# Later start, and a denser end, for the feed-forward loads of a fused Mamba and attention block

## The edit

The loads are the same, in the same order. Counting rows of C from 0, a late load used to follow each row from row 2 on; now one follows each row from row 5 to row 11, and two follow each row from row 12 on. The last late load is issued behind row 17 in place of row 19.

```diff
                     for n in range(STATE):
                         load_row(pair, n)
-                        if pair * STATE + n >= 2:
-                            for dst, src in itertools.islice(late, 1):
+                        if pair * STATE + n >= 5:
+                            for dst, src in itertools.islice(late, 1 if pair == 0 and n < 12 else 2):
                                 sp.dma_start(dst, src).then_inc(s_late, 16)
```

## The computation

```python
h = layernorm(x) * (1 + ca) + sa                 # x: 32 x 256 x 128
u, res = split(h @ W_in)
u = silu(conv1d(u))                              # 256 channels, 4 taps
delta_r, Bm, Cm = split(u @ W_x)                 # 64, 16, 16
delta = softplus(delta_r @ W_dt + b_dt)
for t in range(256):                             # 16 states per channel
    hs = exp(delta[t] * A) * hs + delta[t] * Bm[t] * u[t]
    y[t] = sum_n(hs[:, n] * Cm[t, n])
x = x + ga * (((y + u * D) * silu(res)) @ W_out)
h = layernorm(x) * (1 + cb) + sb
for l in range(2):                               # windowed attention, then gated feed-forward
    h = h + attn(h, wqkv[l], wo[l])
    n = layernorm(shift(h)) * lg[l] + lb[l]
    a, g = split(n @ w1[l] + b1[l])
    h = h + (a * gelu(g)) @ w2[l] + b2[l]
x = x + gb * h
```

## Baseline

| what | value |
|---|---|
| median of 3 runs, us | 342.51 |
| the profiled execution's own time, us | 344.07 |
| its span on the slowest core (core 1), us | 341.6 |
| spans of the 8 cores, us | 334.4 to 341.6 |
| busy share: TensorE, VectorE, ScalarE, GpSimd | 91%, 76%, 72%, 59% |
| core 1: issue of late load w1 of layer 0, at us | 27.90 |
| wqkv of layer 1 | 28.85 |
| w1 of layer 1 | 39.68 |
| wo | 42.01 |
| ln_g | 44.34 |
| the last of the 18 | 94.83 |

### One profiled run, no edit

One profiled execution on the slowest core, in us unless ns is written; L12 is line 12 of the kernel. 1 busy time (PEld: TensorE's weight loads), 2 busy tenths in 40 slices (PEclk: granted clock), 3 DMA queues, 4 the chain that ended last, 5 costly groups with the idle time before them and its releaser, 6 DMA issues.

```text
span 341.6 us, 11047 instructions; the slowest of 8 cores (334.4 to 341.6 us)
## 1 busy us (share of the span) xinstructions
PE 309.7 (91%) x4461; PEld 245.5 (72%) x4461; DVE 259.7 (76%) x457; ACT 246.5 (72%) x495; POOL 201.9 (59%) x241
## 2 busy tenths in 40 slices
PE   8899969999799899697899999999999999998984
PEld 6686756678688577465677787887778878786863
DVE  0557854497999789689899789798897988975622
ACT  2757860778477647378497979989889898896743
POOL 5029965789999999964757455365462762620000
PEclk9899998999999999899899999999999999999999
DMA  7925593142342232000000000000000000000000
GB/s 129 216 63 102 178 197 93 50 101 72 66 106 85 83 86 86 0 1 3 0 3 2 2 4 0 2 2 3 1 2 2 1 2 4 18 2 16 2 15 16
DMA packets 15330, 15.52 MB, mean 45 GB/s; under 512 B 5409, under 2 KB 10127, under 8 KB 15279
## 3 DMA queue, kind: packets, MB, share of 16 engines
q1 hardware_dynamic: 14679, 14.55, 16.9%
q0 software_dynamic: 304, 0.13, 0.5%
q10 hardware_dynamic: 296, 0.13, 0.1%
HBM read 14.35 MB, written 0.59 MB: 44 GB/s over the span
## 4 chain that ended last, share of the span: by engine, by line
PE 47%; issue 19%; ACT 14%; POOL 12%; DVE 7%; POOLq 0%; ACTq 0%; DVEq 0%
POOL hst L564 9%; PE bank L1879 7%; PE dbu L1919 5%; PE bank L2020 4%; PE dbu L1814 3%; ACT pr L984 3%; PE dbu L2104 3%; PE bank L2086 3%; PE bank L2039 3%; PE bank L1845 3%; PE bank L1688 3%; PE dbu L1981 2%; ACT vs L974 2%; ACT vs L975 2%; PE bank L2047 1%
## 5 line engine op out<-in xcount | busy, mean ns | idle before, releaser
L1276 DVE TENSOR_TENSOR_SCAN hst<-dA,dbu 128x1024 f32<-128x1024 f32 x32 | 71.7, 2274 | 20.5 <-PE dbu L1814 19.4
L564 POOL TENSOR_TENSOR hst<-hst,cs 128x1024 f32<-128x1024 f32 x30 | 74.3, 2501 | 8.3 <-DVE hst L1276 8.2
L608 POOL TENSOR_TENSOR rot_a<-rot_a,rot_b 128x512 f32<-128x512 f32 x32 | 40.6, 1283 | 20.7 <-DVE rot_b L1370 20.5
L984 ACT ACTIVATE pr<-dbu,nb,rn 128x128 f32<-128x128 f32 x128 | 48.1, 463 | 2.1 <-DVE nb L1397 1.2
L753 ACT ACTIVATE dA<-delta,a_neg 128x510 f32<-128x510 f32 x64 | 41.5, 709 | 9.4 <-DVE hst L1276 8.1
L1879 PE MATMUL bank<-wqkv,hT 128*128 128x512 f32 x144 | 45.2, 431 | 2.8 <-DVE rot_b L1370 1.5
L1845 PE MATMUL bank<-ident,hst 128*128 128x128 f32 x256 | 34.4, 282 | 6.5 <-issue 3.9
L1845 PEld LDWEIGHTS bank<-ident,hst 128*128 128x128 f32 x256 | 28.7, 144 | 11.0 <-issue 6.1
L1879 PEld LDWEIGHTS bank<-wqkv,hT 128*128 128x128 f32 x144 | 25.3, 192 | 8.1 <-ACT hT L927 1.9
L935 ACT ACTIVATE sqk<-bank 128x512 f32<-128x512 f32 x32 | 19.3, 603 | 11.9 <-PE bank L1879 11.6
L1365 DVE TENSOR_TENSOR rot_a<-bank,tables 128x512 f32<-128x512 f32 x32 | 21.9, 686 | 4.8 <-ACT sqk L935 4.6
(11 more groups left out here) (204 smaller groups left out, 699.0 us busy)
## 6 DMA issues: line engine op xcount, KB each, us to landing
cs<-c_scratch SPq DMA_DIRECT2D x32, 256.0 KB, 3.5
wqkv_whole<-in_wqkv SPq DMA_DIRECT2D x2, 768.0 KB, 7.0
w_whole<-in_w SPq DMA_DIRECT2D x2, 341.0 KB
w_conv<-in_conv_w SPq DMA_DIRECT2D x1, 512.0 KB, 9.7
wo<-in_wo SPq DMA_DIRECT2D x1, 512.0 KB
out<-so SPq DMA_DIRECT2D x4, 128.0 KB, 1.8
xin<-in_x SPq DMA_DIRECT2D x2, 128.0 KB, 3.3
w_in<-in_W_in SPq DMA_DIRECT2D x1, 256.0 KB, 6.1
```

Of the source, the lines that this page charges most:

```text
L564: pool.tensor_tensor(tile, tile, seqs(cs[g % ROWS][:, :]).unsqueeze(2).broadcast_to([128, 2, HALVES, SEQ]), ALU.mult).then_inc(hc_done, 1)
L608: pool.tensor_tensor(rot_a[t][:, c, :], rot_a[t][:, c, :], rot_b[t][:, c, :], ALU.add).then_inc(add_done, 1)
L984: last = act.activation(pr[hp][:, k, :], sc[hp][:, k * 128:(k + 1) * 128], ACT.Exp, scale=rn[e % 2][t][:, h:h + 1], bias=nb[hp][:, k:k + 1])
L1276: dve.tensor_tensor_scan(hst[n % RING][:, :, :, :].rearrange("p b k s -> p (b k s)"), dA[g % DECAYS][:, :, :, :].rearrange("p b k s -> p ( ...
```

## On the chip

The edit cost 0.91% of the run time.

| | before | after |
|---|---|---|
| median, us (5 runs each) | 342.51 | 346.07 |
| range, us | 341.49 to 343.63 | 343.99 to 347.94 |
| ratio to before, with 95% interval | | 1.0091 [1.0051, 1.0132] |
| span of the slowest core in the profiled execution, us | 341.6 | 341.4 |
| that execution's own time, us | 344.07 | 343.99 |

The kernel became slower by about 0.9%. The two profiled executions happen to be equally long: before, it took 344.07 us, longer than any of the five timed ones; after, it was the shortest of five. So one slowest core against the other shows nothing; the cores have to be compared one by one.

A forecast was written before the change was run, and what follows sets the result against it. Between 40 and 72 us the chain of waits was taken to run mostly over TensorE, feeding the scans. Of 2.96 + 1.60 = 4.56 us, about half returns, 2 us net: 340.5 us, between 337.5 and 345.0.

The forecast's parts named there:

- Where the disturbance comes from: Core 1, TensorE between 40 and 72 us: instructions arrive late behind wo and short pieces, standing still 2.96 us.
- That the pause would shrink: TensorE's pause at 45 us, 2.96 us on core 1, should shrink, as large loads moved 348 GB/s with TensorE busy.
- That the long convolution products would hide part of it: From 42 to 57 us, 1.1 MB more meets the products; sixteen long convolution products need few instructions, hiding part.
- Half of 4.56 us returned, 2 us net: Core 1: pause 2.96 us plus 1.60 us extra in four convolution products; about half comes back, 2 us net.
- The end of the loads changes nothing: Last load, issued at 94.83 us, comes some 4 us sooner; bias products at 99.55 us already followed directly: no effect.
- The way to the other side: Longer full stretch holds up TensorE once more; 4.56 us added, half hidden: 345 us; slower by over 0.5%: chance 0.26.

## Looking back

### Why the prediction was wrong

The main cause of the outcome: the four large late loads (w1 of both layers, wqkv of the second, wo; 1.96 MB) now all start between 42 and 49 us (before: between 28 and 42 us), ahead of a block of TensorE's instructions. On some cores that block comes late. TensorE stood still for up to 4.35 us at about 49 us and then ran at half the clock (granted 0.50) through twelve convolution products, 7.59 in place of 5.50 us. Other cores were not held up at all. The time is that of the slowest of eight: over 7 further executions against 26 of the kernel before, its span rose by 1.6 us, from 341.9 to 343.5 us.

Three changes of the place of these loads bear this out, the last most firmly. With the later start alone the pause of 3.80 us stood in the same place and the kernel was slower by 0.69% [0.14, 1.25]; by the means over 17 executions with the later start (this kernel's and the changed one's) and 26 of the kernel before, the loss is 0.38% [0.03, 0.73]. With two of the large loads back at 28 us and the other two moved on to 52 and 56 us, the pause moved to 60 us, and the four cores that had it (3.18 to 5.92 us) had spans of 341.5 to 343.3 us, those without it 333.6 to 334.5; that kernel was slower than before by 0.84% [0.38, 1.31]. With all four ahead of the rows of C, issued between 11 and 18 us, the long pauses were gone (1.26 us at most) and the kernel was faster than before by 1.07% [0.61, 1.53].

- **Where the disturbance comes from: right.** The prediction read the pause of 2.96 us, for which the profile shows no cause, as instructions arriving late behind queued loads. In the kernel before itself no block came on the queue that I take for TensorE's instructions between 38.4 and 45.9 us, and the pause ended at 48.36 us. In the changed kernel none came between 42.8 and 50.9 us on a paused core, and one came at 45.2 us on the core without a pause. That the queued loads are what makes it late follows from the runs that moved them.
- **That the pause would shrink: wrong, and this is the step that failed.** The prediction let the pause of 2.96 us at 45 us get shorter; it became one of up to 4.35 us at 49 us. It rested on the stretch from 34 to 38 us before, in which the same kind of large loads moved 348 GB/s with TensorE busy. That stretch did not test the question: no block came on that core between 22.9 and 38.4 us, and TensorE still had instructions at hand. After the change 318 GB/s moved while TensorE worked 0.64 of 4 us. How fast the queue moved data did not tell how long a block would wait behind it.
- **That the long convolution products would hide part of it: wrong.** The instructions ran out nine products short of the last twelve of them, so the pause stands ahead of these twelve, and the low clock then falls on them: 2.1 us more on top of 4.35.
- **Half of 4.56 us returned, 2 us net: wrong, and wrong in the quantity looked at.** 4.56 us was the pause and the slow products behind it on one core. From the mean products to the res products of the second pair the average of eight cores was 23.3 us before and 23.1 us after, in one execution each: nothing was returned. But cores above 25 us became three in place of one, and it is the slowest core that is timed. Part of the loss is spread, not all of it: over the repeated executions the average core lost 0.9 us and the slowest 1.6. Where the average core loses its 0.9 us stays open, as the profiled executions do not show it.
- **The end of the loads changes nothing: right.** With two late loads a state toward the end and the old start, the time was 0.9993 [0.9939, 1.0048] of before, and in the changed kernel the bias products still began directly behind the work before them.
- **The way to the other side** was named as the longer full stretch holding up TensorE once more than now, at 345 us. It is close to what came, at 346.07 us, except that the pause did not come once more but longer, and on some cores only.

Not settled: how a block and the queued packets share a DMA engine. The Trainium skill, page "DMA: Bandwidth & Descriptors", section "Queues, rings and completion order", says that each engine takes turns between queues packet by packet, several descriptors at a time. No run here varied the size of packets at equal bytes, so whether this or the bytes in front decide the wait stays open.

### What to carry to other kernels

Loads that nothing waits for are not free: in a stretch where TensorE runs hundreds of short products, megabytes queued at once can delay its own instructions, and the idle time shows as "issue" with nothing behind it. Put such loads where TensorE's instructions are few and long and the DMA engines have room (here they were 12% and 3% busy from 20 to 28 us before the loads were moved there), and judge by all cores, since the time is that of the slowest. When an experiment takes a pause away in one place, look whether it stands in the next.

### What the runs showed of the hardware

- A pause for instructions reached 5.92 us, in the kernel with two of the large loads at 52 and 56 us. The Trainium skill, page "Runtime: NRT & Kernel Launch", section "Instruction fetch mechanics", calls the cost of crossing a block mostly hidden. That holds for most blocks of this case: the paused core 6 of the changed kernel took some 35 blocks and had one pause of more than 0.7 us without a cause in the profile, of 4.35 us. It does not hold for the blocks that fall behind the large loads.
- The same 2 KB packets of a row load do not always take the same time. In the changed kernel, between 41 and 49 us, they took 254 to 290 ns on average on cores 0, 3, 5 and 6, and 111 to 147 ns on cores 1, 2, 4 and 7. The first four are those with pauses of 3.28 to 4.35 us, the others had at most 1.35 us; each of the pairs 0 and 1, 2 and 3, 4 and 5, 6 and 7 has one of either kind. Which core of a pair it is can be told: in the three executions with the later start the longer pause is, in all 12 pairs, on the core that reaches the mean products of the second pair later, counted from its own start. Over all 64 cores of the eight traces the average of these packets from 41 to 49 us and the length of the pauses between 42 and 56 us correlate by 0.81. On core 6 of the changed kernel the DMA engines were full (0.97) from 42 to 46 us with only 59 GB/s moving:

```profile
42.00:46.00 4.00, 4.00 (x141) 3.68 (x133) 3.36 (x3) 3.50 (x7) 3.84 (x3) 1.00 0.97 59
```

  That neighbouring cores take bandwidth from each other would fit, but no run tested it.
- The half clock followed the pause: in the changed kernel cores 0, 3 and 6, with pauses of 3.28, 4.35 and 4.35 us, were granted 0.50 of TensorE's clock from 52 to 56 us; core 5, with 3.54 us, 0.65 on average; core 7, without a pause, 1.00.
